# A vision tower on one core: embedding, norms, projections and value returns taken tile by tile, and a softmax product on GpSimd

### Which function is being tuned?

```
x_cat   = concat([x, four copies of x shifted by one pixel diagonally])      # (16, 15, 96, 96)
out     = patches_of_16x16(x_cat) @ W + b                                    # (16, 36, 3840) @ (3840, 192)
h       = layernorm(out) * gamma + beta;  h = concat([cls_tok, h], axis=1)   # (16, 37, 192): 592 tokens
q, k, v = norm(h) @ w_qkv + b_qkv, in 12 heads of 16
attn    = softmax(mix_heads(scale * q k^T, w_l) + b_l)                       # (16, 12, 37, 37)
h       = h + (mix_heads(attn, w_w) + b_w) v @ w_proj + b_proj
z       = norm(h);  probs = softmax(z @ router_w.T);  the two best of 8 experts
h       = h + sum over the two of their balanced weight * (silu(z @ w1[e].T) @ w2[e].T)
```

### What was edited?

*Loads.* The 972 places are sorted by the number of shifts that reach them; a chunk has only as many planes as its places need (PLANES: 5, 5, 5, 5, 5, 3, 2, 2). Each chunk comes in one load with the pixels of the first two tiles (LEAD) behind its planes, 4,096 KB in all, the chunks with few planes first. The pixels of the other three tiles come in loads of 512 KB each, into the room of the ring of w2 buffers. All loads are on SP's queue now. VectorE alone sums a chunk's planes, one instruction for each.

*Tile by tile.* TensorE embeds the first two tiles chunk by chunk as they land and the other tiles one after the other, between the turnings and projections of tiles that are ready. Queries and keys of a tile (four blocks of 96 x 128) go to one bank and are copied at once (qk). The filler matmuls of this stage are gone. VectorE makes the normed rows, in an order written out by hand. The scale of the queries goes into the mixing weights (wls). Keys of the first three pairs are made by one product per half of the channels on VectorE (keys_of_pair), those of images 6 to 9 and 10 to 15 by head, half the channels on VectorE and half on ScalarE, the latter ones inside the pair loop. Values of a tile go to DRAM and come back as soon as they are made; the dense experts' weights, and behind them the two fills, are issued after all five.

*Pair loop.* The product of softmax (normal) and the inverse roots of the second norm (root2) are on GpSimd, in one list with the values (values_mixed). The normed rows are written into xid at once, and GpSimd makes the second copy (second_row). Behind the loop the roots of tiles 3 and 4 stand behind the first group of scatters.

```diff
+OFFSETS = ((1, 1), (2, 2), (2, 0), (0, 2), (0, 0))
+PLACES = window_places()
+PLANES = tuple(max(len(p[3]) for p in PLACES[P * k:P * k + P]) for k in range(KC))
+CHUNK_W = tuple(n * C + LEAD * P for n in PLANES)
+CHUNK_AT = tuple(sum(CHUNK_W[:k]) for k in range(KC + 1))
...
+            for k in CHUNK_ORDER:
+                sp.dma_start(chunk[k], patches[P * CHUNK_AT[k]:P * CHUNK_AT[k + 1]].rearrange("(p n) -> p n", p=P)).then_inc(ld_c[k], 16)
+
+            def pixels_in(i):
+                sp.dma_start(later[:, i - LEAD, :, :].rearrange("p k t -> p (k t)"), pixels[i - LEAD]).then_inc(ld_p[i], 16)
+
+            pixels_in(2)
+            sp.dma_start(gam[:, :], gamma).then_inc(ld_tok, 16)
+            sp.dma_start(bas[:, :, :], base).then_inc(ld_tok, 16)
+            pixels_in(3)
+            sp.dma_start(idn[:, :], ident).then_inc(ld_idn, 16)
             for lo, hi in ((0, HC), (HC, HC + 1)):
                 sp.dma_start(wqkv[lo:hi, :, :], w_in[lo:hi]).then_inc(ld_att, 16)
+            pixels_in(4)
...
+            for i in range(TILES):
+                n = P if i < TILES - 1 else TAIL
+                sp.wait_ge(vn_ready, i + 1)
+                sp.dma_start(vrows[P * i:P * i + n, :], vn[0:n, i, :]).then_inc(v_sent, 16)
+                sp.wait_ge(v_sent, 16 * (i + 1))
+                a, z = WHOLE[i], WHOLE[i + 1]
+                keys = vrows[a * TOK:z * TOK, :].rearrange("(b m) n -> m b n", m=TOK)
+                for r in range(3):
+                    for lo, hi in ((0, 32), (32, TOK)):
+                        sp.dma_start(v3[TOK * r + lo:TOK * r + hi, a:z, :], keys[lo:hi]).then_inc(v_back[i], 16)
...
+            for n, e in enumerate(DENSE):
+                sp.dma_start(w1d[:, n, :, :], w1[:, e, :, :]).then_inc(ld_d[n], 16)
+                sp.dma_start(w2d[:, n, :, :], w2[:, e, :, :]).then_inc(ld_d[n], 16)
             sp.wait_ge(zero_set, 2)
             sp.dma_start(xrows.rearrange("(s p) n -> p s n", p=P),
                          zero[:, :].unsqueeze(1).to_broadcast([P, NOROW // P, CW])).then_inc(cleared, 16)
...
+            def normal(j):
+
+                b = j % 2
+                pool.wait_ge(sum_done, j + 1)
+                pb = prob[:, b, :].rearrange("p (g m) -> p g m", g=HEADS)
+                nc.gpsimd.tensor_tensor(pb, pb, sm[:, b, :].unsqueeze(2).to_broadcast([P, HEADS, TOK]), ALU.mult).then_inc(p_done, 1)
+
+            def root2(i):
+                pool.wait_ge(spread2_ready, i + 1)
+                root(2 * TILES + i, mv[:, i, 1:2], r2s[:, i:i + 1], eps2_in, rs2_ready, i + 1)
+
+            def second_row(i):
+                pool.wait_ge(x2_ready, i + 1)
+                nc.gpsimd.tensor_copy(xid[:, i, 1, 0:C], xid[:, i, 0, 0:C]).then_inc(row_made, 1)
...
+            values_mixed(0)
+            normal(0)
+            values_mixed(1)
+            normal(1)
+            pool.wait_ge(ld_rt, 64)
+            nc.gpsimd.tensor_copy(xid[:, :, :, C:CW], ids).then_inc(id_set, 1)
+            for j in range(PAIRS):
+                if j - 2 in TILE_AFTER:
+                    root2(TILE_AFTER[j - 2])
+                if j + 2 < PAIRS:
+                    normal(j + 2)
+                    values_mixed(j + 2)
+                if j - 2 in TILE_AFTER:
+                    second_row(TILE_AFTER[j - 2])
+            pool.wait_ge(cleared, 32)
+            pool.wait_ge(id_set, 1)
+            scatter(0)
+            root2(TILES - 2)
+            root2(TILES - 1)
+            second_row(TILES - 2)
+            second_row(TILES - 1)
+            scatter(1)
+            scatter(2)
...
+                if j == 0:
+                    values_out(4)
+                    queries_keys_out(4)
+                    for g in range(HEADS // 2):
+                        scale_keys(g, *GROUP_B)
+                    expo(2)
+                    for g in range(HEADS // 2, HEADS):
+                        scale_keys(g, *GROUP_B)
+                elif j + 2 < PAIRS:
+                    if j <= 2:
+                        act.wait_ge(qk_ready, TILES)
+                        for g in range(6 * (j - 1), 6 * j):
+                            scale_keys(g, *GROUP_C)
...
+            for k in CHUNK_ORDER:
+                n = PLANES[k]
+                dve.wait_ge(ld_c[k], 16)
+                if n == 2:
+                    nc.vector.tensor_tensor(wsum[:, k, :], chunk[k][:, 0:C], chunk[k][:, C:2 * C], ALU.add).then_inc(w_summed, 1)
+                else:
+                    nc.vector.reduce_sum(wsum[:, k, :], chunk[k][:, 0:n * C].rearrange("p (s n) -> p n s", s=n), AX.X).then_inc(w_summed, 1)
...
+            def third(i):
+
+                dve.wait_ge(rs_ready, SPREADS.index((1, i)) + 1)
+                nc.vector.tensor_scalar(xn[:, i, :], h[:, i, :], mv[:, i, 0:1], rs[:, i:i + 1],
+                                        ALU.subtract, ALU.mult).then_inc(xn_ready, 1)
+
+            def keys_of_pair(j):
+
+                dve.wait_ge(qk_ready, (74 * j + 73) // P + 1)
+                for c in range(2):
+                    nc.vector.tensor_tensor(
+                        ks[0:HC, c, 2 * j:2 * j + 2, :].rearrange("p a (g m) -> p a g m", g=HEADS),
+                        qk[0:HC, 2 + c, 2 * j * TOK:2 * (j + 1) * TOK].rearrange("p (a m) -> p a m", a=2).unsqueeze(2).to_broadcast([HC, 2, HEADS, TOK]),
+                        wls[:, c, :].unsqueeze(1).unsqueeze(3).to_broadcast([HC, 2, HEADS, TOK]), ALU.mult).then_inc(ks_pair, 1)
+
+            def scale_keys(g, a, z):
                 nc.vector.tensor_scalar(
-                    ks[0:HC, c, a:a + IMAGES // 2, g * TOK:(g + 1) * TOK],
-                    kt[:, c, a * TOK:(a + IMAGES // 2) * TOK].rearrange("p (b m) -> p b m", m=TOK),
-                    wl[:, c, g:g + 1], None, ALU.mult).then_inc(ks_dve, 1)
-
-            for c in range(2):
-                dve.wait_ge(qk_ps, 1 + c)
-                nc.vector.tensor_copy(kt[:, c, 0:2 * QH].rearrange("p (a t) -> p a t", a=2),
-                                      ps[0:HC, 4 + 2 * c:6 + 2 * c, 0:QH]).then_inc(k_ready, 1)
-                dve.wait_ge(k_ready, 1 + c)
-                if c == 0:
-                    dve.wait_ge(ld_att, 96)
-                for g in DVE_G:
-                    scale_keys(c, g, 0)
-            second = [(c, g) for c in range(2) for g in DVE_SECOND]
+                    ks[0:HC, 0, a:z, g * TOK:(g + 1) * TOK], qk[0:HC, 2, a * TOK:z * TOK].rearrange("p (b m) -> p b m", m=TOK),
+                    wls[:, 0, g:g + 1], None, ALU.mult).then_inc(ks_dve, 1)
...
+            first(0)
+            first(1)
+            second(0)
+            second(1)
+            third(0)
+            first(2)
+            third(1)
+            second(2)
+            first(3)
+            third(2)
+            dve.wait_ge(ld_att, 96)
+            nc.vector.tensor_scalar(wls[:, :, :], wl[:, :, :], SCALE, None, ALU.mult).then_inc(wl_scaled, 1)
+            dve.wait_ge(wl_scaled, 1)
+            keys_of_pair(0)
+            second(3)
+            first(4)
+            third(3)
+            second(4)
+            keys_of_pair(1)
+            third(4)
...
-            for c, g in second[6:8]:
-                scale_keys(c, g, 1)
+            keys_of_pair(2)
             soft_b(0)
             soft_a(1)
             soft_b(1)
+            dve.wait_ge(qk_ready, 3)
+            for g in range(HEADS):
+                scale_keys(g, *GROUP_B)
...
+                if 1 <= j <= 2:
+                    dve.wait_ge(qk_ready, TILES)
+                    for g in range(6 * (j - 1), 6 * j):
+                        scale_keys(g, *GROUP_C)
+                if j + 2 < PAIRS:
+                    soft_b(j + 2)
                 if j - 2 in TILE_AFTER:
                     norm2b(TILE_AFTER[j - 2])
...
+            embed(2)
+            embed(3, CHUNK_ORDER[:half_order])
+            pe.wait_ge(ld_idn, 16)
+            turn_normal(0)
+            embed(3, CHUNK_ORDER[half_order:])
+            pe.wait_ge(ld_att, 96)
+            pe.wait_ge(pads_set, 4)
+            values(0)
+            queries_keys(0)
+            turn_normal(1)
+            embed(4)
+            values(1)
+            queries_keys(1)
+            turn_normal(2)
             pe.wait_ge(ld_bl, 16)
             scores(0)
+            values(2)
+            queries_keys(2)
+            turn_normal(3)
             scores(1)
-            pe.wait_ge(vn_ready, TILES)
-            keep_clock(1)
-            for n in range(2):
-                pe.wait_ge(exp_done, n + 1)
-                keep_clock(WARM)
-            pe.wait_ge(ld_rt, 64)
+            values(3)
+            queries_keys(3)
+            turn_normal(4)
...
+                if j == 0:
+                    values(4)
+                    queries_keys(4)
```

### Where does the old version spend its time?

One profiled execution on the slowest core, in us unless ns is written; L12 is line 12 of the kernel. 1 busy time (PEld: TensorE's weight loads), 2 busy tenths in 40 slices (PEclk: granted clock), 3 DMA queues, 4 the chain that ended last, 5 costly groups with the idle time before them and its releaser, 6 DMA issues.

```text
span 220.1 us, 3083 instructions
## 1 busy us (share of the span) xinstructions
PE 180.0 (82%) x1030; PEld 141.3 (64%) x1030; DVE 100.2 (46%) x286; ACT 51.6 (23%) x118; POOL 84.6 (38%) x104
## 2 busy tenths in 40 slices
PE   0199892699959999297399799449999999999993
PEld 0199750357424456254388468329999999899993
DVE  3232673067385968949855878004110110100165
ACT  2000010144834223222202108102222222222100
POOL 1466398400077559608602627100243243323100
PEclk9999999569995589879659999958999999999999
DMA  6999999996657000000000102937999999910422
GB/s 228 427 424 338 278 209 229 148 216 171 142 115 202 0 0 3 0 3 0 0 0 1 62 1 67 260 90 211 282 285 311 270 281 263 260 55 3 116 67 66
DMA packets 21775, 33.50 MB, mean 152 GB/s; under 512 B 2461, under 2 KB 16309, under 8 KB 21760
## 3 DMA queue, kind: packets, MB, share of 16 engines
q1 hardware_dynamic: 19520, 28.51, 50.1%
q10 hardware_dynamic: 1008, 3.28, 3.9%
q0 software_dynamic: 1232, 1.52, 2.3%
HBM read 25.47 MB, written 8.80 MB: 156 GB/s over the span
## 4 chain that ended last, share of the span: by engine, by line
PE 51%; DVE 19%; DMA 13%; POOL 7%; issue 4%; ACT 3%; ACTq 1%; POOLq 0%; SPq 0%; DVEq 0%
PE ps L1112 13%; DMA idn<-in_ident 9%; PE ps L1122 9%; PE ps L911 6%; PE ps L893 4%; PE ps L1056 4%; PE ps L932 3%; DMA xrows<-xid,sidx 3%; POOL xn L374 2%; PE ps L920 2%; PE ps L1097 2%; DVE prob L635 2%; DVE mx L632 2%; DVE h L820 2%; DVE nt L580 2%
## 5 line engine op out<-in xcount | busy, mean ns | idle before, releaser
L388 POOL TENSOR_TENSOR vw<-v,wm 111x768 f32<-111x768 f32 x16 | 30.4, 1923 | 35.8 <-DMA v<-vrows 21.1
L411 POOL DMA_INDIRECT yrows<-early,sid x15 | 14.7, 977 | 40.7 <-ACT early L543 40.7
L1112 PE MATMUL ps<-early,w1r 96*128 96x128 f32 x240 | 29.7, 277 | 0.0
L1112 PEld LDWEIGHTS ps<-early,w1r 96*128 96x128 f32 x240 | 28.9, 194 | 0.6 <-issue 0.5
L830 DVE COPY early<-ps 96x256 f32<-96x256 f32 x15 | 6.3, 421 | 49.7 <-PE ps L1097 29.3
L847 PE MATMUL ps<-early 128*128 128x192 f32 x80 | 15.2, 354 | 10.8 <-DVE early L593 10.8
L1122 PE MATMUL ps<-w2r,early 128*128 128x192 f32 x120 | 22.0, 326 | 0.0
L847 PEld LDWEIGHTS ps<-early 128*128 128x128 f32 x80 | 14.6, 210 | 11.1 <-issue 11.1
L1122 PEld LDWEIGHTS ps<-w2r,early 128*128 128x128 f32 x120 | 19.2, 190 | 0.0
L911 PE MATMUL ps<-early,qt 97*64 97x444 f32 (+1 forms) x64 | 17.5, 682 | 0.3 <-ACT qt L453 0.3
L402 POOL DMA_INDIRECT xrows<-xid,sidx x10 | 9.9, 991 | 19.0 <-DVE sidx L703 16.1
(11 more groups left out here) (143 smaller groups left out, 247.6 us busy)
## 6 DMA issues: line engine op xcount, KB each, us to landing
w1r<-in_w SPq DMA_DIRECT2D x15, 384.0 KB, 6.7
w2r<-in_w SPq DMA_DIRECT2D x15, 384.0 KB
xrows<-zero SPq DMA_DIRECT2D x1, 4342.5 KB, 41.7
early<-in_patch_w SPq DMA_DIRECT2D x4, 960.0 KB, 11.6
early<-in_pixels ACTq DMA_DIRECT2D x4, 640.0 KB, 11.8
early<-xrows SPq DMA_DIRECT2D x15, 96.5 KB, 1.9
v<-vrows SPq DMA_DIRECT2D x6, 192.0 KB
yrows<-zero SPq DMA_DIRECT2D x1, 960.0 KB, 6.5
```

Source lines behind the costliest of these rows:

```text
L388: nc.gpsimd.tensor_tensor(vw[:, j % 2, a, :, :], v3[:, 2 * j + a, :].unsqueeze(1).to_broadcast([CHK, GQ, C]), wm[:, :, :], ALU.mult).then_ ...
L411: nc.gpsimd.indirect_dma_start(out=yrows, out_offset=bass.IndirectOffsetOnAxis(ap=sid[:, t:t + 1], axis=0), in_=yo[:, t % 4, :], in_offset ...
L1112: m = nc.tensor.matmul(ps[:, s % 2, P * i:P * i + P], w1r[:, s % RING, c, P * i:P * i + P], xgt[0:HC, s % 3, c, :], start=(c == 0), stop=( ...
```

### How fast was the old version?

| | us |
|---|---|
| median of 3 runs (220.2 to 226.26) | 221.98 |
| profiled execution, its own time | 221.93 |
| its span, first to last instruction | 220.1 |
| busy in the span: PE / DVE / POOL / ACT | 180.0 / 100.2 / 84.6 / 51.6 |
| mean granted TensorE clock, share of full | 0.899 |

### What happened to the run time?

New time over old: 0.954, so faster.

The changed kernel took 213.34 us (median of four, 210.40 to 215.00) against 221.45 for the kernel before on the same chip: ratio 0.954, interval 0.944 to 0.964. The profiled execution took 215.0 us with a span of 213.2; before it was 221.93 and 220.1.

The account below looks back on a forecast made before the run. No engine was full; chains between engines set each stage (GpSimd the norms, TensorE the projections, three engines handing over pairs in the loop). -21.5 - 1.6 + 2 + 0 = -21.1 from 221.93 gave 201 us, range 191 to 213.

Parts of the forecast that it names:

- the start: Up to pair 0's transposition: first statistics at 16.3 us, pair 0 turned at 43.1 instead of 64.56, -21.5 us.
- the loop: From pair 0's transposition to the end of tile 2's turning: steps sum to 53.0 for 54.6 us, -1.6.
- the tail: After the loop (choosing, scattering, experts): later roots and a dropped copy together 0 us (-1 to +4).
- the mark: End of the transposition of tile 2's normed rows, closing the loop; forecast at 96.1 us, before at 119.17.
- my central case: Whole kernel: 201 us, spanning 196 to 207, chance 0.55.
- +2 for the clock: Pair loop: TensorE's clock may fall after waits near 50 and 72 us, costing 2 us (0 to 6).
- what decides is the queue: Product on GpSimd: pair j+1's product stands behind two value products of pair j, 3.85 us.
- double price: Start, VectorE's strided sums of five planes: at twice 1.1 us they would end 3.5 us later.
- The fill: Rival, tail: zero fill lands late, first scatter waits from 95 to 105 us; 211 us, chance 0.06.
- The loads: Rival, start: a lone load queue is slower, so loads gain nothing; 206 or 214.8 us, chance 0.05.
- both port rivals: VectorE's waits for GpSimd: ports spare the new products, 192 us, chance 0.16; or cost more, 212 us, chance 0.12.
- The rival with TensorE at 1.2 GHz: Start and loop: TensorE stays at the low clock without filler matmuls; 231 us, half-low some 217, chance 0.06.

Follow-up runs that it names:

- R: The changed kernel with the roots of tiles 3 and 4 on GpSimd ahead of the first scattering: 203.71 us, ratio 0.924; run again, 202.25 us, 0.915.
- experiment 5: R run once more, unchanged, as the base of the runs beside it: 202.25 us, ratio 0.915.
- experiment 2: The changed kernel with six more filler matmuls ahead of tile 3's turning, roots left behind the scattering: 205.65 us, ratio 0.935.
- Experiment 3: The changed kernel with ScalarE's scalings of keys 6 to 9 ahead of tile 4's values: 205.55 us, executions from 200.49 to 210.80, no ratio.
- experiment 12: R with filler matmuls ahead of pairs 0 and 2, pair 5's scores and the second-norm turnings of tiles 0 and 1: 194.72 us, ratio 0.883.
- experiment 10: The kernel before, with only softmax's product moved to GpSimd: 215.52 us, ratio 0.979.
- experiment 6: R with softmax's product back on VectorE: 213.36 us, ratio 0.962.
- experiment 9: R with GpSimd's roots of tiles 0 to 2 ahead of mixing the values of the pair before: 202.98 us, ratio 0.913.
- 14: The changed kernel with all edits of start (first load on two queues) and roots, and all fillers, the loop's too: 190.87 us, ratio 0.869.

### Why was the prediction wrong?

Against the profiled execution, 215.0 us for 201, the forecast's terms failed by 2.0 in the start, 2.8 in the loop and 9.4 in the tail.

**Tail: the step that failed.** "The roots of tiles 3 and 4 now stand on GpSimd behind the first four scatters ... Tile 3's rows come 5.5 instead of 4.0 us after the mark, and everything to the second placing 1.0 later", sum 0 (-1 to +4). The place was right, the size was not. I had the first scatter 1.1 us ahead of the mark (95 for 96.1); it began 1.4 us behind, so that tile 3's rows were turned 7.9 us after the mark. And I had let TensorE's clock out of this stage altogether. It idled 4.4 us and then ran the choosing and the dense layer at 0.54: third ranking 22.4 us after the mark instead of 13.1. R removes the wait and with it the clock's share (tail 98.1 us in experiment 5, 110.4 here); experiment 2 removes the clock's share alone. Experiment 3 shows the case that I had reckoned with: scatters 1.9 us ahead of the mark, tile 3 after 4.6 us, a tail of 98.5. Whether it came about hung on TensorE's clock at the loop's end (1.00 in the changed kernel, 0.57 there), which my sum left out. The gain that I did count, the copy that falls away, is there: from the third ranking to the first slot 12.8 us for 13.9. With the roots in the right place the kernel takes 202 to 204 us, so this term alone carried the time out of my central case.

**Loop.** My steps without the clock summed to 53.0; with the clock up they sum to 49.1 (experiment 12). I had put +2 for the clock, "two such stretches with one round of scores each"; it cost 57.8 - 49.1 = 8.7 in the profiled execution, and 5.6 to 7.1 in two profiles of R. So two errors of opposite sign, together 2.8. Neither part shows in the change as a whole, nor does what I missed most: the product's move was not a price of 1.1 for 0.62 us but the loop's largest gain, 9.9 us in experiment 10 and 7.8 in experiment 6, each with its effect on the clock. I wrote that "what decides is the queue" and looked only at what the product waits for there. What the queue does is the reverse: GpSimd can't run ahead with its values any more, so VectorE's keys find it idle (4.31 us became 1.22); how much of the 9.9 us is this, how much the product's own time off VectorE and how much the clock, is not separated. From 44.7 to 57.8 the loop then lost 13.1: at least 4.4 us for what the change puts into it (experiment 12's 49.1 over 44.7; tile 4's projections and more keys are among it, not separated here), the rest for the clock.

**Start.** -19.5 for -21.5. The loss lies ahead of the first statistics, 18.66 for 16.3 us; from there to pair 0 it was 26.4 us for my 26.8, with some waits longer and the product shorter than I had them. The lone queue carried nearly what I took (416 GB/s from 8 to 16 us, 295 before that). The sums of five planes took 1.71 us, halfway between my 1.1 and the "double price" that I had named and set aside, and VectorE ended them at 17.8; base landed near 18.4 instead of 15.9. Values of tile 0 waited 0.58 us for a bias that they don't use. The keys of pair 0 waited 1.59 us for the projections, where I had 0.5. The product took 0.93 us, for my 1.1. The Trainium skill, GPSIMD Engine Reference, section "Elementwise — side-by-side cycle accounting", from which the estimate was 0.96, comes nearer to that row than my price did.

**The rivals.** The fill was on time: that rival falls. The loads gained. Ports: both port rivals describe single rows rightly (keys 1.55 or 3.24 us for six in the changed kernel, by what GpSimd did just then), neither the sum. The rival with TensorE at 1.2 GHz had the mechanism that cost most; it took some 15 us in the profiled execution (8.7 in the loop, 6 in the tail), half of the 30 that the rival counted. I gave it 0.06 as an all-or-nothing case, and in my own case it stood at 2 us, in the loop alone.

What stays open: which work makes the loop at full clock 4.4 us longer than experiment 10's; and what settles at which pair the clock falls, since the same program showed two places, and with it whether the scatters come ahead of the mark.

### What carries over to other kernels?

When an operation moves to another engine's queue, list at each place what stands ahead of it and who idles meanwhile, and price the idle time of TensorE twice: as the wait, and as the stretch at 1.2 GHz behind it, which here cost more than the wait. Ask also when the idle engine arrives there: one and the same list held tile 3's rows 4.6 us behind the mark in one execution and 7.9 in another. Moving work to an engine can pay by what it keeps that engine from starting early, as with the keys of experiment 10. When a wait goes, look which other one ends at the same moment (sums and base's load here, root and value product in experiment 9): only taking both away pays.

### What did the runs show of the hardware?

One reduction of 960 columns to 192 on VectorE took 1.15 us when the five summands of a result lie next to each other and 1.71 when they lie 768 bytes apart; with three summands, 576 columns, it was 0.75 and 0.81. A lone DMA queue moved 295 GB/s from 4 to 8 us and two moved 425, while both moved over 400 from 8 to 16. TensorE's clock fell at different pairs in two executions of one program. Matmuls whose results nobody reads, put into its idle time, kept it at 1.00 through the loop (experiments 12 and 14). That they narrow the spread of times isn't shown: four executions lie within 1.6 us in experiment 12, and so do R's four in experiment 5.
